# Zero products on TensorE in the first attention, an earlier temperature product, and a fourth hidden buffer in the last experts

**Trace summary.** How to read it: one execution, slowest core, us unless ns; L and a number is a source line. 1 busy time by engine, 2 the same in 40 slices (tenths; PEclk the granted TensorE clock), 3 DMA queues, 4 the chain that set the end, 5 groups by cost and what they waited for, 6 DMA issues and landing times.

```text
span 193.6 us, 2980 instructions; the slowest of 8 cores (191.4 to 193.6 us)
## 1 busy us (share of the span) xinstructions
PE 170.9 (88%) x1061; PEld 118.3 (61%) x1065; DVE 115.3 (60%) x307; ACT 115.8 (60%) x218; POOL 44.0 (23%) x49
## 2 busy tenths in 40 slices
PE   7947999757459999998999999999899999989793
PEld 2413453244237454564999997688767676646692
DVE  0599986999993120039331415497856757373884
ACT  3529776687896766936636366656676565415530
POOL 4023681499923000000484411000000000000000
PEclk9995555555555555999999999999999999999998
DMA  5979900000001500037740000025200000000000
GB/s 174 282 119 335 325 8 0 2 2 3 0 0 26 221 3 0 0 115 277 158 93 0 0 0 3 3 54 135 54 3 0 0 3 0 0 3 2 0 0 27
DMA packets 4118, 11.78 MB, mean 61 GB/s; under 512 B 488, under 2 KB 1800, under 8 KB 3464
## 3 DMA queue, kind: packets, MB, share of 16 engines
q1 hardware_dynamic: 3816, 10.80, 19.8%
q10 hardware_dynamic: 288, 0.80, 1.3%
HBM read 9.09 MB, written 0.13 MB: 48 GB/s over the span
## 4 chain that ended last, share of the span: by engine, by line
PE 64%; DVE 13%; ACT 12%; issue 4%; DMA 4%; POOL 1%; ACTq 0%; DVEq 0%; POOLq 0%
PE ps L105 16%; PE ps L1110 7%; PE ps L1372 6%; PE ps L662 6%; ACT e1all L852 4%; PE ps L1349 4%; PE ps L574 4%; PE ps L624 4%; DMA queries<-in_queries 4%; PE ps L116 4%; DVE minv L994 2%; PE ps L538 2%; PE ps L1336 2%; DVE bst L1034 2%; PE ps L1337 1%
## 5 line engine op out<-in xcount | busy, mean ns | idle before, releaser
L574 PE MATMUL ps<-K,Q 24*128 24x512 f32 x32 | 17.7, 672 | 8.1 <-ACT e1all L852 7.0
L852 ACT ACTIVATE e1all<-ps,minv 128x512 f32<-128x512 f32 x32 | 20.2, 690 | 6.5 <-DVE minv L994 6.4
L105 PE MATMUL ps<-XnTp,W1p 128*128 128x256 f32 x150 | 22.0, 291 | 0.6 <-ACT XnTp L1139 0.5
L1438 ACT ACTIVATE e1all<-e1all,mn 128x768 f32<-128x768 f32 x16 | 15.0, 937 | 11.0 <-DVE mn L1529 10.8
L1034 DVE BATCH_NORM_STATS2 bst<-e1all 128x6 f32<-128x512 f32 x32 | 20.5, 681 | 1.2 <-ACT e1all L852 1.1
L994 DVE TENSOR_REDUCE minv<-ps 128x2 f32<-128x1024 f32 x16 | 19.3, 1218 | 2.6 <-PE ps L574 2.6
L116 PE MATMUL ps<-zeros 128*128 128x512 bf16 x71 | 18.6, 409 | 1.6 <-DVE zeros L953 1.2
L105 PEld LDWEIGHTS ps<-XnTp,W1p 128*128 128x128 f32 x150 | 18.9, 189 | 1.7 <-ACT XnTp L1139 1.0
L1145 ACT ACTIVATE e1all<-ps,late 128x256 f32<-128x256 f32 x32 | 12.5, 472 | 10.1 <-PE ps L105 10.1
L574 PEld LDWEIGHTS ps<-K,Q 24*128 24x128 f32 x32 | 7.3, 291 | 16.4 <-ACT e1all L852 11.4
L438 POOL TENSOR_TENSOR W1p<-W1raw,W1p 128x512 fp32r<-128x512 f32 (+1 forms) x10 | 15.4, 1542 | 0.8
(11 more groups left out here) (221 smaller groups left out, 322.8 us busy)
## 6 DMA issues: line engine op xcount, KB each, us to landing
W1raw<-in_eW SPq DMA_DIRECT2D x2, 1024.0 KB, 16.2
W<-in_eW SPq DMA_DIRECT2D x2, 1024.0 KB, 13.2
W1raw<-in_up SPq DMA_DIRECT2D x1, 1152.0 KB, 5.0
e1all<-in_wod SPq DMA_DIRECT2D x1, 832.0 KB, 9.8
e2all<-in_wqkv SPq DMA_DIRECT2D x1, 768.0 KB, 9.9
Kc<-e2all SPq DMA_DIRECT2D x2, 384.0 KB, 4.4
keys<-in_keys ACTq DMA_DIRECT2D x1, 516.5 KB, 5.2
Kc<-Kc SPq DMA_DIRECT2D x1, 384.0 KB, 3.9
```

The costliest lines, as they stand in the source:

```text
L105: mm = nc.tensor.matmul(out, lhsT(i), rhs(j), start=(n == 0), stop=(n == len(PASSES) - 1))
L574: mm = nc.tensor.matmul(ps[:, 2 * (h % 2) + q, :], t["Q1"][base:base + ROWS, quad, q * P:(q + 1) * P], t["K1"][base:base + ROWS, quad, :], ...
L852: a = nc.scalar.activation(t["e1"][h % NE1ST][:, q, :], ps[:, 2 * (h % 2) + q, :], ACT.Exp, scale=-1.0, bias=t["minv"][h // GH][:, h % SID ...
L1438: nc.scalar.activation(e, e, ACT.Exp, scale=-1.0, bias=t["mn"][:, u % 2:u % 2 + 1], accum_out=t["den1"][:, u:u + 1]).then_inc(s["e_ready"], 1)
```

**Old kernel.**

| what | value |
|---|---|
| time, median of 3 | 197.14 us (196.25 to 197.64) |
| profiled execution: its time, span of the slowest core | 195.38 us, 193.6 us |
| busy PE, DVE, ACT, POOL | 170.9, 115.3, 115.8, 44.0 us |
| granted clock of TensorE, cores 0 to 7 | 0.839 to 0.866 |

**Task.**

```python
# attention 0, one of four stages; 16 heads of depth 8, 256 queries, 512 keys
qk = einsum('bhqd,bhkd->bhqk', Q, K);  scores = qk / sqrt(dk)
feats = stack([scores.mean((-2,-1)), scores.max(-1).mean(-1), var(softmax(scores), ddof=1).mean(-1)])
t = exp(clip(linear(gelu(linear(gelu(linear(feats,w1)),w2)),w3), log .1, log 10))   # one temperature per head
out = softmax(qk / (2*t)) @ V
...
# experts 1, the last stage
x = x + shared_swiglu(x) + sum over the top 2 of 8 experts: score * (silu(x@w1[e]) * (x@w3[e])) @ w2[e]
```

**Patch.** Zero products are put into each head's slot (WARM gives their numbers, 79 in all), between the three temperature products of the first group, ahead of some second scores, and ahead of three groups of products behind the slots. The scores of one head move ahead of the second temperature product. The temperature's scale and inverse are taken one slot earlier or ahead of the statistics in it. Behind the slots the second temperature product stands ahead of the pair of scores. Experts 1 gets four hidden buffers in place of three and runs its up products three experts ahead.

```diff
@@ -71,6 +71,7 @@
 K1_BANK = (0, 1, 4, 5)
 LOG_T_MIN, LOG_T_MAX = -2.302585092994046, 2.302585092994046
 MASKED = 1e30
+WARM = (11, 5, 5, 3, 5, 3, 3, 11, 7, 8, 0, 5, 3, 3, 3, 4)
 E = 2.718281828459045
 PASSES = ((0, 0), (1, 0), (0, 1))
 
@@ -689,6 +690,17 @@
         pe.wait_ge(s["wqkv_split"], 3)
         product(nc, ps[:, K1_BANK[m], :], lambda p: t["wkvp"][p][:, m * P:(m + 1) * P], lambda p: t["LTp"][p][:, 0:SK]).then_inc(s["k1_mm"], 1)
 
+    def warm(h):
+
+        if h == CT_STEP + 1:
+            pe.wait_ge(s["ct_out"], 1)
+        if h == V_STEP + 1:
+            pe.wait_ge(s["v_out"], 1)
+        if h == V_STEP + 3:
+            pe.wait_ge(s["k_whole"], QUADS - 1)
+        bank = 7 if h <= CT_STEP else 6 if h <= V_STEP or h > V_STEP + 2 else 5
+        keep_busy(nc, t, WARM[h], bank)
+
     pe.wait_ge(s["zeros_set"], 1)
     keep_busy(nc, t, 16, 1)
     pe.wait_ge(s["first_loaded"], 16)
@@ -703,7 +715,7 @@
     score1(0)
     score1(1)
     for h in range(H0):
-        if 1 <= h and h + 1 < H0:
+        if 1 <= h and h + 1 < H0 and h != GH + 3:
             score1(h + 1)
         for k in range(1, QUADS):
             if h == K_STEP[k]:
@@ -717,26 +729,39 @@
         if h == GH + 1:
             maxima_transpose(0)
         if h == GH + 2:
+
             temperature1(0)
-        if h == GH + 3:
-
+            keep_busy(nc, t, 2, 6)
+            score1(h + 2)
+            keep_busy(nc, t, 3, 6)
             temperature2(0)
+            keep_busy(nc, t, 3, 6)
             temperature3(0)
         if LAG <= h < H0 - 1:
+            if h > LAG:
+                keep_busy(nc, t, 7 if h == LAG + 1 else 5, 6)
             score2(h - LAG)
+        warm(h)
 
     g = ALONE
     maxima_transpose(1)
     values(0, range(1))
     temperature1(1)
+    values(0, range(1, 2))
+    temperature2(1)
     score2_pair(g)
-    temperature2(1)
+    values(0, range(2, KT))
     temperature3(1)
 
+    score2_free(g + 2)
+    keep_busy(nc, t, 3, s2_banks(g + 2)[0])
     score2(g + 2)
     values1(0)
-    values(0, range(1, KT))
+    score2_free(g + 3)
+    keep_busy(nc, t, 4, s2_banks(g + 3)[0])
     score2(g + 3)
+    pe.wait_ge(s["ot0_out"], 1)
+    keep_busy(nc, t, 3, 6)
 
     for k in range(1, QUADS - 1):
         score2_pair(g + 4 * k)
@@ -913,7 +938,7 @@
             maxima_rows(0)
         if h == GH + 2:
             temperature(0)
-        if h == LAG + 1:
+        if h == LAG:
             inverse(0)
         if h > LAG:
             exps2(h - LAG - 1)
@@ -1029,6 +1054,8 @@
             row_min(h + 1)
         if GH <= h <= GH + 2:
             row_min(h + 2)
+        if h == GH + 3:
+            temperature_scale(0)
         dve.wait_ge(s["e1_ready"], h + 1)
         for q in range(QT):
             ins = nc.vector.bn_stats(t["bst"][h // GH][:, column(h) % GH * QT + q, :], t["e1"][h % NE1ST][:, q, :])
@@ -1039,8 +1066,6 @@
             features()
         if h == GH + 2:
             temperature_log(0)
-        if h == GH + 3:
-            temperature_scale(0)
 
     def output_copy(k):
         dve.wait_ge(s["pv_mm"], k + 1)
@@ -1603,8 +1628,8 @@
 
 
 PLACE = [E1, *range(E1)]
-NHID = 3
-DOWN1_BANKS = (3, 4, 5, 7)
+NHID, NSILU = 4, 3
+DOWN1_BANKS = (4, 5, 7, 6)
 
 
 def down1_bank(e):
@@ -1645,17 +1670,19 @@
 
     def down(e):
         pe.wait_ge(s["hid_ready"], e + 1)
+        if e == DOWN1_BANKS.index(6):
+            pe.wait_ge(s["shifted1"], 1)
         if e >= len(DOWN1_BANKS):
             pe.wait_ge(s["z_added"], e - len(DOWN1_BANKS) + 1)
         for i in range(QT):
             mm = nc.tensor.matmul(ps[:, down1_bank(e), i * P:(i + 1) * P], t["hid"][e % NHID][:, i * P:(i + 1) * P], t["wd"][:, PLACE[e], :],
                                   start=True, stop=True)
         mm.then_inc(s["z_mm"], 1)
-    up(0)
-    up(1)
+    for e in range(NHID - 1):
+        up(e)
     for e in range(NE1):
-        if e + 2 < NE1:
-            up(e + 2)
+        if e + NHID - 1 < NE1:
+            up(e + NHID - 1)
         down(e)
 
 
@@ -1671,9 +1698,9 @@
     load_table(nc, t, ACT.Silu, 10)
     for e in range(NE1):
         act.wait_ge(s["u_mm"], e + 1)
-        if e >= NHID:
-            act.wait_ge(s["hid_ready"], e - NHID + 1)
-        nc.scalar.activation(t["hid"][NHID + e % NHID], ps[:, e % NHID, 0:SQ], ACT.Silu).then_inc(s["silu"], 1)
+        if e >= NSILU:
+            act.wait_ge(s["hid_ready"], e - NSILU + 1)
+        nc.scalar.activation(t["hid"][NHID + e % NSILU], ps[:, e % NHID, 0:SQ], ACT.Silu).then_inc(s["silu"], 1)
 
 
 def experts1_vector(dve, st, nc, t, s):
@@ -1690,7 +1717,7 @@
         dve.wait_ge(s["silu"], e + 1)
         if e >= NHID:
             dve.wait_ge(s["z_mm"], e - NHID + 1)
-        nc.vector.tensor_tensor(t["hid"][e % NHID], t["hid"][NHID + e % NHID], ps[:, e % NHID, SQ:2 * SQ], ALU.mult).then_inc(s["hid_ready"], 1)
+        nc.vector.tensor_tensor(t["hid"][e % NHID], t["hid"][NHID + e % NSILU], ps[:, e % NHID, SQ:2 * SQ], ALU.mult).then_inc(s["hid_ready"], 1)
 
     def add(e):
         dve.wait_ge(s["z_mm"], e + 1)
```

**Effect.** Run time went up by 3.1%.

The changed kernel takes 202.25 us (median of 4 runs, 201.97 to 202.8) against 197.17 us before (196.25 to 197.64): 1.031 times as long, 95% interval 1.025 to 1.0375. The chip has a second, slower state, and every ratio here counts only runs that are not put down to it, so it can differ from that of the two medians (1.026 here). The forecast was 188.5 us.

What follows compares the result with a forecast made beforehand. The prediction took TensorE's half clock in the first attention, and the waits for it on VectorE and ScalarE, as the cost. Gains of about 2, 4, 1, 1 and 0.7 us made 8.7 us, giving 188.5 us, range 185.5 to 193.0.

Steps and rivals of the forecast that it cites:

- I expect the clock to hold: First attention: zero products, eleven in slot 0 and some five a slot, keep TensorE busy and at full clock.
- The losing case: Clock still falls on the slowest core; 79 zero products add 32 us to TensorE, about 206 us; slower by over 1%: 0.08.
- slots: Head slots of the first attention: about 2 of the 2.6 us that VectorE waits for scores come back.
- last experts: Last experts: one expert's six up products move into the router's idle time, some 0.7 us gained.
- 1 at the second Gelu: Behind the slots: 1 us gained of the 1.20 us the second Gelu waits for a product behind a pair of scores.
- some 1 for shorter products and smaller waits: Shorter temperature products and smaller waits: some 1 us gained.
- The second exponentials: Behind the slots on ScalarE: about 4 of the 4.4 us of waits for scores ahead of them come back.

**Why the prediction was wrong: the clock was lost at a place that was not looked at, and the slowest core decides.**

The main cause: behind the head slots, in the second temperature network, some cores lose TensorE's full clock near 60 us and, with the changed order of the work there, one or two of eight get it back only near 88 us. On the slowest of them twelve exponentials that wait for TensorE's scores take 24.45 us instead of 13.93, and it ends at 200.3 us where cores that hold the clock end at 187.0 to 189.2. The metric takes the slowest core, and in each of four runs at least one had fallen for that long (a mean clock of 0.924 to 0.932, at 199.3 to 201.0 us). With ten more zero products in that network the clock stayed at full on all cores, and the kernel took 192.6 us, 0.982 of before.

**"I expect the clock to hold" was the step that failed.** It was drawn from the slots, and there it was right: the eleven zero products of the first slot fill the gap that had cost the clock near 15 us, and the granted clock is 1.00 from there to 60 us on all eight cores. The network behind the slots was only read for its waits (1.20 us at the second Gelu), not for what TensorE does in it. It got no zero products, and without them it does not hold the clock on every core: the zero products put into it held it at 1.00 on all eight. Before the change that could not be seen, because the clock was low there anyhow. A forecast of a clock over a whole phase has to be made stretch by stretch, and for the worst of the cores.

**The losing case was named, but with the wrong mechanism and price.** The forecast said that if the clock still fell on the slowest core, all 79 zero products of the slots would run at half clock, for about 206 us and a chance of 0.08. (The change adds 114 zero products in all; the other 35 were not priced.) That 206 lies near the measured 202.25 us is luck. The slots' products did no harm: with the slots as changed and only the part behind them as before, the kernel took 192.52 us. What costs is the part behind them at half clock. All rows have the changed slots; the second adds two things to the first at once:

| behind the slots | time |
|---|---|
| old order, no new zero products | 192.52 us |
| new order (earlier temperature product, values split around it), no new zero products | 196.24 us |
| new order with ten zero products | 202.25 us |
| the same ten, later values pieces back in one run | 194.06 us |
| new order with ten, values split, and ten more in the network | 192.6 us |

The comparisons were made on different occasions, with before at 196.2 to 197.2 us, so differences under 1 us say nothing. The old order loses the clock too, on more cores (29 of 32 have a mean clock below 0.995, against 12 of 32 in the changed kernel), but for 3 to 7 us in the execution that was traced, and by the mean clocks of the others for an estimated 15 us at most. With the new order some cores stayed down for 20 us and more (27 in the changed kernel, 20 without the zero products behind the slots). The split of the values decides this: with only its later pieces moved back, no core in 10 runs had a mean clock below 0.973, an estimated 10 us. Why it does so stays open. The ten zero products work both ways: without them all eight cores fell; on a fallen core each costs over 0.4 us (4.2 us on the chain of waits).

**Of the gains, two terms were forecast nearly right and two too high.** On a core that held the clock: slots 1.65 us (forecast 2), last experts 0.6 us from the transposes to the store (15.27 to 14.66; forecast 0.7), but the network only 0.9 us (forecast 1 at the second Gelu and some 1 for shorter products and smaller waits). The second exponentials were to gain about 4 us. That is what the profiled core could give (17.60 to 13.93), but the page shows the slowest core, on which the clock came back near 76 us. The seven other cores had it back by 70 us, as core 0 in two windows of its own:

```profile
66.00:68.00 2.00, 2.00 (x20) 0.87 (x24) 0.76 (x2) 1.21 (x3) 0.00 (x0) 0.50 0.50 212
68.00:70.00 2.00, 2.00 (x23) 1.04 (x15) 0.43 (x1) 0.65 (x1) 0.00 (x0) 0.88 0.00 0
```

There the gain was 0.7 us (14.61 to 13.93), and the whole gain of a held core against it is 4.5 us (191.5 to 187.0), about half of the 8.7 us that were forecast. A late core is usual before the change (in 20 of 26 further runs some core has a mean clock of 0.838 to 0.840, like the 0.839 of the profiled slowest core), so its 3.7 us are real; but when it gains them another core becomes the slowest. With the clock held, the slowest cores, at 189.2 us, were those that began their first exponential at 16.5 us and not at 14.4. Even with the clock held on every core, the forecast of 188.5 us would thus have been low: with cores at 187.0 to 189.2 us and 1.8 us between span and time (202.1 less 200.3) it would be about 191 us, an estimate, inside the stated range of 185.5 to 193.0, and the kernel that held it, with ten zero products more, took 192.6 us.

The Trainium skill's page "TensorE: Matmul & The Clock Gate", section "HAM oscillation — how this bites in real kernels", names long idle gaps of TensorE as what drops the clock. By that rule the slowest core would have kept it: its longest wait between 57 and 61 us was 0.53 us, and it fell. The measurement decides, and the rule was not enough here. The same page of the Trainium skill, in "What's actually happening", says that the monitor's window runs free of the kernel's start; that would fit a fall on changing cores, but no run here shows it.

**What to carry to other kernels.**

Closing the one gap in which the clock was lost only moves the question to the next stretch that may lose it, so follow the granted clock of all cores through every stretch behind it. On several cores a fall on one, whichever it is, is a loss on all: a price has to be put on the fallen core, with everything that was added behind it at half clock. Before a gain is summed from the slowest core's waits, look whether another core has the same waits: it is the slowest core after the gain that counts.

**What was not expected of the hardware.**

- The clock fell without a long idle time of TensorE: busy 1.95 of 2 us and 1.48 of 2 us in the two windows before, no wait above 0.53 us. Another core with the same 1.95 and 1.48 us (core 0) kept it.
- It then stayed at 0.50 while TensorE was busy 8.00 of 8 us (72 to 80 us), and rose at 88 us.
- Identical programs differ: in one execution of the changed kernel two cores were low for 27 us, one for about 3 us (core 3), and the other five not between 12 and 110 us.
- What followed the network set how long a low clock can last: 3 to 7 us in the traced execution with the old order (an estimated 15 us at most in the others), up to 27 us with the new one. It does not fix it: in the same program one core was back after about 3 us.
